# Recurrent layer in the slots: order in the DMA queue and on VectorE, gates by tanh

## The diff under test

Four things change. In the DMA queue, the shift of a sequence whose recurrent layer has ended is issued before the copies of the values of the tile two slots ahead, not after them and the feed-forward's shift. On VectorE, the scales of the state's norm and of the result's norm stand after four of the slot's eight masks, and the addition of the state after all eight. The halves and ones of sigmoid(v) = (1 + tanh(v/2)) / 2 move into VectorE's two elementwise steps, which turn from two-input operations into three-operand ones; the state comes out doubled, and its norm takes four times the epsilon.

```diff
@@ -37,7 +37,7 @@
 C_B2 = C_LNB + DEPTH
 C_B1 = C_B2 + DEPTH
 NVEC = C_B1 + DEPTH * 2 * HB
-C_OMR, C_OMK, C_NBZ, C_NBH = NVEC, NVEC + 1, NVEC + 2, NVEC + 3
+C_OMR, C_OMK, C_HBZ, C_BHP = NVEC, NVEC + 1, NVEC + 2, NVEC + 3
 
 
@@ -708,7 +709,7 @@
 
     def invert(self, act, b):
         act.wait_ge(self.varied, b + 1)
-        self.k.nc.scalar.activation(self.rstd, self.k.ps[:, self.bank + 1, :], ACT.Ln, bias=LN_EPS).then_inc(self.logged, 1)
+        self.k.nc.scalar.activation(self.rstd, self.k.ps[:, self.bank + 1, :], ACT.Ln, bias=self.eps).then_inc(self.logged, 1)
         act.wait_ge(self.logged, b + 1)
         self.k.nc.scalar.activation(self.rstd, self.rstd, ACT.Exp, scale=-0.5).then_inc(self.rstd_made, 1)
@@ -735,7 +738,7 @@
         x, y = (lambda b: k.x[:, b, :]), (lambda b: k.y[:, b, 1:PADT])
         self.before = SlotNorm(k, "gru_before", LA_S, sq, rstd, x, y, gate)
         self.middle = SlotNorm(k, "gru_middle", LA_PT, own_sq, own_rstd, lambda b: self.state, lambda b: self.normed,
-                               lambda b: (self.scanned, b + 1), gain=k.vcol(C_GAMMA))
+                               lambda b: (self.scanned, b + 1), gain=k.vcol(C_GAMMA), eps=4 * LN_EPS)
         self.after = SlotNorm(k, "gru_after", LA_PT, own_sq, own_rstd, x, y, lambda b: (self.done, b + 1))
 
@@ -760,7 +763,7 @@
     def split(self, dve, b):
         k, nc = self.k, self.k.nc
         dve.wait_ge(self.projected, 2 * b + 2)
-        nc.vector.tensor_scalar(self.pos, k.ps[:, LA_PT + 1, :], k.vcol(C_BH), 0.0, ALU.add, ALU.max).then_inc(self.split_made, 1)
+        nc.vector.tensor_scalar(self.pos, k.ps[:, LA_PT + 1, :], k.vcol(C_BHP), 0.5, ALU.add, ALU.max).then_inc(self.split_made, 1)
         nc.vector.tensor_scalar(self.low, k.ps[:, LA_PT + 1, :], k.vcol(C_BH), 0.0, ALU.add, ALU.min).then_inc(self.split_made, 1)
         dve.wait_ge(*self.before.is_ready(b))
@@ -772,16 +775,17 @@
         act.wait_ge(self.split_made, 2 * b + 2)
         if b >= 1:
             act.wait_ge(self.scanned, b)
-        nc.scalar.activation(self.low, self.low, ACT.Sigmoid).then_inc(self.opened, 1)
-        nc.scalar.activation(self.write, self.z, ACT.Sigmoid, bias=k.vcol(C_BZ)).then_inc(self.opened, 1)
-        nc.scalar.activation(self.keep, self.z, ACT.Sigmoid, bias=k.vcol(C_NBZ), scale=-1.0).then_inc(self.opened, 1)
+        nc.scalar.activation(self.low, self.low, ACT.Tanh, scale=0.5).then_inc(self.opened, 1)
+        nc.scalar.activation(self.write, self.z, ACT.Tanh, bias=k.vcol(C_HBZ), scale=0.5).then_inc(self.opened, 1)
+        act.wait_ge(self.opened, 3 * b + 2)
+        nc.scalar.activation(self.keep, self.write, ACT.Copy, bias=0.5, scale=-0.5).then_inc(self.opened, 1)
 
     def scan(self, dve, b):
         k, nc = self.k, self.k.nc
         dve.wait_ge(self.opened, 3 * b + 3)
-        nc.vector.tensor_tensor(self.low, self.low, self.pos, ALU.add).then_inc(self.steps, 1)
+        nc.vector.scalar_tensor_tensor(out=self.low, in0=self.low, scalar=0.5, in1=self.pos, op0=ALU.mult, op1=ALU.add).then_inc(self.steps, 1)
         dve.wait_ge(self.steps, 2 * b + 1)
-        nc.vector.tensor_tensor(self.write, self.low, self.write, ALU.mult).then_inc(self.steps, 1)
+        nc.vector.scalar_tensor_tensor(out=self.write, in0=self.write, scalar=1.0, in1=self.low, op0=ALU.add, op1=ALU.mult).then_inc(self.steps, 1)
         dve.wait_ge(self.steps, 2 * b + 2)
         nc.vector.tensor_tensor_scan(self.state, self.keep, self.write, 0.0, ALU.mult, ALU.add).then_inc(self.scanned, 1)
@@ -954,13 +958,13 @@
         copy_halves(1)
         for slot in range(self.SLOTS):
             ahead = self.tile_in(slot + 2)
+            norm, down, gru = self.group_in(slot + 1, 0), self.group_in(slot - 1, 2), self.gru_in(slot - 1, 5)
+            if gru is not None:
+                shift(DEPTH * B + gru)
             if ahead is not None:
                 copy_halves(ahead)
-            norm, down, gru = self.group_in(slot + 1, 0), self.group_in(slot - 1, 2), self.gru_in(slot - 1, 5)
             if norm is not None:
                 shift_z(norm)
-            if gru is not None:
-                shift(DEPTH * B + gru)
             if down is not None and down // B in (0, DEPTH):
                 shift(down + B)
@@ -1339,7 +1343,8 @@
                 for c in range(HB):
                     gelu(ups, c)
             if gates is not None:
-                act.preload_act_table_set("sigmoid_and_others")
+                if ups is None:
+                    act.preload_act_table_set("gelu_and_others")
                 self.gru.open_gates(act, gates)
             if ups is not None or gates is not None:
@@ -1452,13 +1457,17 @@
             first, project, middle = (self.gru_in(slot, s) for s in (1, 2, 4))
             middle_ends, final_ends = self.gru_in(slot - 1, 4), self.gru_in(slot - 1, 5)
             if n is not None:
-                for h in range(H8):
+                for h in range(H8 // 2):
                     mask(n, h)
             if middle_ends is not None:
                 self.gru.middle.scale(dve, middle_ends)
-                self.gru.add_state(dve, middle_ends)
             if final_ends is not None:
                 self.gru.after.scale(dve, final_ends)
+            if n is not None:
+                for h in range(H8 // 2, H8):
+                    mask(n, h)
+            if middle_ends is not None:
+                self.gru.add_state(dve, middle_ends)
             if last is not None:
                 copy_turned(last)
@@ -1565,14 +1574,14 @@
                 dve.wait_ge(k.loaded, 48)
                 nc.vector.tensor_scalar(k.vec[:, C_OMR:C_OMK + 1], k.vec[:, C_MUR:C_MUK + 1], -1.0, 1.0,
                                         ALU.mult, ALU.add).then_inc(prepared, 1)
-                nc.vector.tensor_scalar(k.vec[:, C_NBZ:C_NBH + 1], k.vec[:, C_BZ:C_BH + 1], -1.0, None,
-                                        ALU.mult).then_inc(prepared, 1)
+                nc.vector.tensor_scalar(k.vec[:, C_HBZ:C_HBZ + 1], k.vec[:, C_BZ:C_BZ + 1], 0.5, None, ALU.mult).then_inc(prepared, 1)
+                nc.vector.tensor_scalar(k.vec[:, C_BHP:C_BHP + 1], k.vec[:, C_BH:C_BH + 1], 0.5, None, ALU.add).then_inc(prepared, 1)
                 for first in range(2):
                     nc.vector.tensor_scalar(k.near[:, first, 0:WIN], k.mask[:, WIN:2 * WIN], -1.0, NEVER, ALU.mult, ALU.min).then_inc(prepared, 1)
                     nc.vector.tensor_scalar(k.near[WIN:P, first, WIN:P], k.mask[WIN:P, 2 * WIN:KEYS], -1.0, NEVER, ALU.mult, ALU.min).then_inc(prepared, 1)
                 nc.vector.memset(k.near[0:WIN, 0, WIN:P], NEVER).then_inc(prepared, 1)
...
```

More of the change, by code:

```diff
@@ L686, with __init__ @@
 class SlotNorm:
-    def __init__(self, k, name, bank, sq, rstd, src, dst, gate, gain=None):
+    def __init__(self, k, name, bank, sq, rstd, src, dst, gate, gain=None, eps=LN_EPS):
         self.k, self.bank, self.sq, self.rstd, self.src, self.dst, self.gate, self.gain = k, bank, sq, rstd, src, dst, gate, gain
+        self.eps = eps
         self.centred, self.squared, self.varied, self.logged, self.rstd_made, self.ready = (
@@ L1554, in _ @@
                 act.wait_ge(k.loaded, 48)
-                act.wait_ge(prepared, 10)
+                act.wait_ge(prepared, 11)
                 for s in plan:
@@ L1574, in _ @@
                 nc.vector.tensor_scalar(k.near[0:WIN, 1, WIN:P], k.mask[0:WIN, 0:WIN], -1.0, NEVER, ALU.mult, ALU.min).then_inc(prepared, 1)
-                dve.wait_ge(prepared, 10)
+                dve.wait_ge(prepared, 11)
                 for s in plan:
@@ L1582, in _ @@
                 pe.wait_ge(k.loaded, 48)
-                pe.wait_ge(prepared, 10)
+                pe.wait_ge(prepared, 11)
                 for s in plan:
```

## What the kernel has to compute

```python
k = y @ Wz + bz                      # log-space scan in the reference; equal to:
z = sigmoid(k)                       # write gate; 1 - z is the keep gate
a = y @ Wh + bh
g = where(a >= 0, a + 0.5, sigmoid(a))
h[t] = (1 - z[t]) * h[t-1] + z[t] * g[t]
out = (h - mean) * rsqrt(var + 1e-5) * gamma + beta + y
x = x + out
```

## The kernel as it stood

| | before |
|---|---|
| median of 3 runs, us | 1278.09 (1270.11 to 1279.16) |
| the profiled execution, us | 1270.47 |
| its span, us | 1268.6 |
| TensorE (PE) busy | 1154.6 us, 91% |
| VectorE (DVE) busy | 905.8 us, 71% |
| ScalarE (ACT) busy | 891.7 us, 70% |
| GpSimd (POOL) busy | 602.5 us, 47% |
| chain that ended last | PE 71%, ACT 10%, DVE 7%, issue 5%, DMA 3%, SPq 2% |

### One profiled run, no edit

How to read it: one execution, slowest core, us unless ns; L and a number is a source line. 1 busy time by engine, 2 the same in 40 slices (tenths; PEclk the granted TensorE clock), 3 DMA queues, 4 the chain that set the end, 5 groups by cost and what they waited for, 6 DMA issues and landing times.

```text
span 1268.6 us, 39845 instructions
## 1 busy us (share of the span) xinstructions
PE 1154.6 (91%) x15724; PEld 696.5 (55%) x15724; DVE 905.8 (71%) x2406; ACT 891.7 (70%) x2386; POOL 602.5 (47%) x396
## 2 busy tenths in 40 slices
PE   5899999999999977799999999898888899999995
PEld 1355555555555542476666666554555466666662
DVE  2498887887988845687777677757776577777762
ACT  5666666665766647587877787777878678877872
POOL 0265655665655521474655455333343345654540
PEclk8999999999999989899999999999999899999998
DMA  4622222222222214111211121011110111111101
GB/s 159 240 60 70 71 60 57 74 72 59 76 55 68 62 28 136 38 35 23 48 39 34 23 48 30 18 30 25 22 38 18 38 26 39 39 39 26 31 22 42
DMA packets 35657, 67.24 MB, mean 53 GB/s; under 512 B 6752, under 2 KB 8032, under 8 KB 35472
## 3 DMA queue, kind: packets, MB, share of 16 engines
q1 hardware_dynamic: 35472, 64.69, 19.3%
HBM read 15.32 MB, written 1.11 MB: 13 GB/s over the span
## 4 chain that ended last, share of the span: by engine, by line
PE 71%; ACT 10%; DVE 7%; issue 5%; DMA 3%; SPq 2%; POOL 1%; ACTq 0%; DVEq 0%; POOLq 0%
PE ps L481 11%; PE ps L462 8%; PE ps L1149 6%; PE ps L1079 5%; PE ps L1112 4%; PE ps L1020 4%; PE ps L1051 4%; PE ps L1030 4%; PE ps L1091 3%; PE ps L1021 3%; ACT arena L1260 3%; PE ps L1119 3%; PE ps L1155 3%; DMA arena<-arena 2%; PE ps L489 2%
## 5 line engine op out<-in xcount | busy, mean ns | idle before, releaser
L417 POOL TENSOR_TENSOR arena<-arena 128x1024 f32<-128x1024 f32 x128 | 241.0, 1893 | 173.1 <-DVE arena L595 173.1
L538 ACT ACTIVATE arena<-arena 128x512 f32<-128x512 f32 x256 | 182.5, 714 | 135.7 <-DVE arena L581 135.6
L978 POOL TENSOR_TENSOR arena<-arena 128x1024 f32<-128x1024 f32 x64 | 121.4, 1896 | 253.7 <-DVE arena L1394 253.7
L1260 ACT ACTIVATE arena<-arena 128x128 f32<-128x128 f32 x512 | 198.1, 390 | 44.9 <-DVE arena L1386 44.6
L581 DVE CUSTOM_DVE_ANT_0 arena<-ps,arena 128x512 f32<-128x512 f32 x256 | 164.3, 688 | 44.5 <-PE ps L462 41.9
L1386 DVE CUSTOM_DVE_ANT_0 arena<-ps,near,arena 128x128 f32<-128x128 f32 x512 | 144.1, 347 | 53.4 <-PE ps L1079 53.4
L481 PEld LDWEIGHTS ps<-arena 32*64 32x64 f32 x8192 | 122.8, 132 | 72.9 <-issue 43.8
L591 DVE STREAM_TRANSPOSE arena<-arena 128x1024 f32<-128x1024 f32 x128 | 156.8, 1233 | 2.5 <-POOL arena L417 2.0
L481 PE MATMUL ps<-arena 32*64 32x128 f32 x8192 | 140.5, 278 | 19.8 <-issue 14.7
L985 POOL TENSOR_TENSOR arena<-arena 128x1024 f32<-128x1024 f32 x64 | 150.9, 2358 | 0.7 <-PE ps L1051 0.7
L462 PE MATMUL ps<-arena 64*128 64x512 f32 x512 | 140.8, 632 | 2.8 <-issue 1.0
(11 more groups left out here) (127 smaller groups left out, 2070.7 us busy)
## 6 DMA issues: line engine op xcount, KB each, us to landing
arena<-arena SPq DMA_DIRECT2D x192, 128.0 KB, 2.4
arena<-arena SPq DMA_DIRECT2D x64, 192.0 KB, 2.6
arena<-rel_rows SPq DMA_DIRECT2D x16, 448.0 KB, 9.0
arena<-arena SPq DMA_DIRECT2D x64, 64.0 KB, 2.1
arena<-y SPq DMA_DIRECT2D x32, 128.0 KB, 2.3
arena<-arena SPq DMA_DIRECT2D x16, 127.8 KB, 2.4
arena<-in_wqkv SPq DMA_DIRECT2D x2, 768.0 KB, 6.5
x<-in_x SPq DMA_DIRECT2D x4, 256.0 KB, 4.7
```

Of the source, the lines that this page charges most:

```text
L417: nc.gpsimd.tensor_tensor(e, e, scale, ALU.mult).then_inc(self.normed, 1)
L538: nc.scalar.activation(self.e[:, r % 3, i, :], self.neg[:, i, :], ACT.Exp, bias=self.nmax[:, i:i + 1], scale=-1.0, accum_out=self.sums[:, ...
L1260: nc.scalar.activation(self.e[:, s, h, :], self.neg[:, h, :], ACT.Exp, bias=self.nmax[:, h:h + 1], scale=-1.0, accum_out=self.sums[:, s, h ...
```

## Expected

It took TensorE to bound the kernel, busy 91% of the span with 71% of the chain of waits. Terms 3 + 2.5 - 0.7, about 5 us, from 1278.1 gave 1271 to 1273; it took 1271 us, range 1260 to 1278.

## On the chip

New time over old: 0.9894, so faster.

| | before | after |
|---|---|---|
| median, us | 1273.89 of 8 runs (1268.10 to 1279.16) | 1262.49 of 8 runs (1255.19 to 1266.34) |
| ratio of times, after to before | | 0.9894, 95% interval 0.9869 to 0.9918 |
| the profiled execution's span, us | 1268.6 | 1260.9 |

Over 8 runs the median of before is 1273.89 us, not the 1278.09 of the three shown ahead. The ratio stands for 13.5 us, with an interval of 10.4 to 16.7 (1273.89 times what is missing to 1). It is the ratio on record and not the quotient of the two medians; these differ by 11.4 us.

The account below looks back on a forecast made before the run.

Parts of the forecast that it names:

- this term: Shift first in the DMA queue: TensorE's waits for shifted rows, at most 4.7 us, of which 3 us gained.
- Table loads: In three of four gate slots a 1.28 us load goes; about 1.1 us each, 3.3 us, of which 2.5 kept.
- The gates' new forms: Keep gate's wait for the write gate and VectorE's three-operand forms: cost perhaps 0.7 us over four sequences.
- Norms amid the masks: Moving norm scales up between VectorE's masks brings nearly nothing, since the reciprocal root sets their start; counted 0.
- The feared cost: VectorE idles about 1.1 us between mask halves, plus 0.70 us of scale; 14 us in eight slots, ending at 1287.

## Looking back

### Why the prediction was right in direction and half the size

The forecast was 1271 us, 5 us faster by its sum, with a range of 1260 to 1278; 1262.49 us was measured, 13.5 us faster by the ratio. The range held the time; the sum was too small. Part of the distance from 1271 to 1262.49 is the start: the forecast counted from 1278.09, the median of three runs, and over eight runs that median is 1273.89. By its sum it would then have been 1269. The chances were 0.76 for a change within 1% and 0.20 for more; the ratio of 0.9894, with its interval of 0.9869 to 0.9918, lies at that edge and does not tell the two apart.

**Main cause: the shift no longer stands behind other transfers in the DMA queue.** Of 9.9 us that the trace shows gained in the recurrent layer's slots, 7.2 are the slots after the third (1.13) and the last sequence's shift (6.09). With the shift alone moved the kernel was 6.9 us faster (ratio 0.9946, 0.9922 to 0.9970); with it put back in the changed kernel only 1.8 us stayed (0.9986, 0.9966 to 1.0006). The mechanism was as forecast: the shift's source was finished by VectorE at 994.30 us, but the shift was issued at 1002.71, behind a values' copy that waited until 1000.06 and two issues of 1.34 and 0.59 us. The Trainium skill, "DMA: Bandwidth & Descriptors", section "Anatomy of one DMA — SWDGE (gpsimd) path", puts a transfer's semaphore wait on the issuing sequencer, ahead of its dispatch. That section is about transfers issued by GpSimd and these are issued by SyncE; their queue in this trace agrees with it, since the shift, 8.4 us after its source was finished, went out behind the copy's wait.

**The step that failed is the size of this term.** It counted 3 us, from 2.7 us of TensorE's waits for shifted rows between 780 and 1000 us and a guess that the last sequence's wait, which lies beyond that stretch, would equal the longest seen, 2.0 us; of these 4.7 us it kept 3. The last wait alone was 4.7 us. The wait also cost more than its length, and the forecast had no term for that: in the 5 us behind it TensorE's granted clock was 0.54, and two projections took 2.07 and 1.92 us where the changed kernel has 1.12 and 1.02. That one slot gave 6.1 us, although TensorE now waits 0.63 us there for the feed-forward's shift. The third sequence's 1.96 us wait was followed by a projection of 1.12 us at the full clock, and there 1.1 us came back, since TensorE now waits 0.67 us for the masks. The second sequence's wait of 0.73 us gave nothing, because the next wait, for a copy by ScalarE, grew from 0.39 to 1.19 us. With the shift moved half the way, the wait was 3.24 us and the clock still fell; the slot gained 2.0 us, not 6.1. How long the wait is does not settle it alone: in the changed kernel with the shift put back the third sequence's wait was 1.96 us again, and the two projections behind it took 1.80 and 1.92 us. The Trainium skill, "TensorE: Matmul & The Clock Gate", section "Part 1: The HAM clock gate", under "What's actually happening", has two levels, 1.2 and 2.4 GHz; the products of 2.07 beside 1.12 us agree with them.

**Table loads: right.** The forecast was 1.1 us in each of three gate slots, 2.5 us kept of 3.3. The slots after them gained 0.93, 0.88 and 0.93 us, 2.7 together, in the change; 0.92, 0.87 and 0.92 with the shift put back; 0.92, 1.27 and 0.92 with the norms put back; and nothing with the shift alone. The third sequence's gate slot after the change (timeline: start us, us, engine and line; table loads L1342 and L1350, the tanh L778 and L779, the copy L781, the masks L1391, the exponentials L1264):

```profile
902.58 1.28 ACT L1342 ACT_TABLE_LOAD   x1
...
905.60 0.64 ACT L778 ACTIVATE arena<-arena 128x512 f32<-128x512 f32 x1
...
906.12 0.72 ACT L779 ACTIVATE arena<-arena,vec 128x512 f32<-128x512 f32 x1
...
906.88 0.63 ACT L781 ACTIVATE arena<-arena 128x512 f32<-128x512 f32 x1
...
907.52 1.28 ACT L1350 ACT_TABLE_LOAD   x1
...
909.33 0.35 DVE L1391 CUSTOM_DVE_ANT_0 arena<-ps,near,arena 128x128 f32<-128x128 f32 x1 [0.45 <-PE ps L1083]
...
909.72 0.40 ACT L1264 ACTIVATE arena<-arena 128x128 f32<-128x128 f32 x1
```

One load of 1.28 us stands ahead of gelu and none ahead of the tanh, and the first exponential starts 0.39 us after the first mask started, where it was 1.71 before.

**The gates' new forms: counted at 0.7 us, found at nearly nothing.** VectorE's three-operand steps take 0.68 and 0.69 us, as the two-input ones did. The gate activations from the first start to the last end were 1.86 us in the third sequence's slot before and 1.91 after: the copy is 0.08 us shorter than the sigmoid it replaces, and that pays most of the wait for the tanh.

**Norms amid the masks: counted at 0, and they cost 0.4 us in one slot.** The forecast held that the reciprocal root, not the masks, sets when a scale starts. After the change, at the norm of the first sequence's result (timeline; masks L1391, the exponential that makes the reciprocal root L714, the scale L719):

```profile
833.12 0.35 DVE L1391 CUSTOM_DVE_ANT_0 arena<-ps,near,arena 128x128 f32<-128x128 f32 x1
...
833.96 0.63 ACT L714 ACTIVATE arena<-arena 128x512 f32<-128x512 f32 x1
...
834.62 0.69 DVE L719 TENSOR_TENSOR y<-ps,arena 128x512 f32<-128x512 f32 x1 [1.14 <-ACT arena L714]
...
835.23 0.34 DVE L1391 CUSTOM_DVE_ANT_0 arena<-ps,near,arena 128x128 f32<-128x128 f32 x1
```

The fourth mask (start 833.12) is done by about 833.5, and VectorE then idles 1.14 us until the exponential (L714) ends at 834.59; the scale starts at 834.62, 0.03 us behind it. Before, it started 0.02 us behind it (834.54 and 834.52). So the reason for counting no gain was right. TensorE's waits for the two scales were 3.9 and 1.8 us before and 3.9 and 1.9 after, and with the norms put back behind the masks the time was the same (0.9890 against 0.9894). The feared cost, masks late by some 1.8 us in eight slots, mostly did not reach the end: here the second half of the masks started at 835.23, and ScalarE, which takes their exponentials after the first half's, had begun those only at 834.85. In one slot it did, in the tile with the second sequence's gates: TensorE, which must not overwrite the scores before the last mask has read them, waited 1.50 us for the masks, and with the scales put back behind the masks that tile was 0.39 us shorter.

**What stays open.** The traces account for 9.9 us in these slots. The medians differ by 11.4 us, the ratio stands for 13.5 with an interval that begins at 10.4, and the timed parts, 6.9 us for the shift alone and 1.8 for all but the shift, add up to 8.7. Single executions of one kernel spread over some 11 us here, and the profiled executions differ by up to 9.8 us before the first tile; whether the change has a further part outside these slots was not settled.

### What to carry to other kernels

In an in-order DMA queue, look for a transfer whose source is long finished but whose issue stands behind another's wait; the price is read at the consumer, instance by instance, to the end of the last one. A wait of the TensorE should be priced together with the products behind it: here 4.7 us of waiting cost 6.1. An earlier place in an engine's program brings nothing where the operand arrives later than that place, and what it was moved ahead of can pay: here 0.4 us in one slot.

### What was not expected of the hardware

The granted clock fell behind each of the three waits at the last sequence's shift, of 4.68, 4.19 and 3.24 us (0.54, 0.50 and 0.66 in the 5 us after, by windows that start within 1 us of the wait's end). Behind shorter waits it fell in some executions and not in others, with the same instructions there. Behind the 1.96 us wait at the third sequence's shift it was 1.00 in the kernel before and 0.66 in the change with the shift put back, again over 5 us. In the tile of the first sequence's result, where every trace has a wait of 2.3 us, it was 0.87 in the change and 1.00 with the shift put back, worth 0.75 us at that tile. What decides it was not found.

Over the eight runs of the changed kernel, the time went roughly with the mean granted clock: 1255.19 us at 0.983, 1266.12 at 0.974, but the longest, 1266.34, at 0.977.

An issue in the DMA queue right behind a values' copy took 0.86 to 1.35 us at the last sequence's shift and 0.54 at the third's, whichever transfer it was for.
